# FFN, attention, FFN on eight cores: the hidden width in three chunks instead of two halves, and the weights in smaller pieces

## Chip, cores and metric

The kernel runs on the eight cores of one Trainium2 chip. Each core computes two of the sixteen batch rows, 1,024 rows of 256 numbers, and reads all the weights. The cores exchange nothing. The metric is device microseconds of the slowest core, taken as the median of several runs.

## What is computed

A layer of three steps, each added to its input: half an FFN, self-attention, and the same half FFN again. Attention has 16 heads of width 16 over 512 positions, causal, and takes the normed input as query, key and value. Each linear step of the FFN first rounds both its operands to a 4-bit grid, in blocks of 16 with a scale each.

```python
def fp4_linear(x, w):
    return jnp.einsum('bsk,nk->bsn', fp4_quant_dequant(x), fp4_quant_dequant(w))

def _L0_ffn_ref(x, w_gate, w_up, w_down):      # H, I = 256, 704
    h = jax.nn.silu(fp4_linear(x, w_gate)) * fp4_linear(x, w_up)
    return fp4_linear(h, w_down)

x = x + 0.5 * _L0_ffn_ref(_layernorm(x), w_gate, w_up, w_down)
x = x + _L0_attn_ref(_layernorm(x))
x = x + 0.5 * _L0_ffn_ref(_layernorm(x), w_gate, w_up, w_down)
```

## The kernel before

The kernel is written out by hand for five engines, and the order of the work on each is a list: `TENSOR_ORDER`, `VECTOR_ORDER`, `SCALAR_ORDER` and `GPSIMD_ORDER` name a stage and a unit (`gate_up:5`), and each engine goes through its list strictly in order. A unit waits on semaphores for its inputs and, in `wait_free`, for the unit that held its PSUM bank before. `PSUM_ORDER` has one row for each of seven banks and lists who holds it in turn; the eighth bank is scratch for small statistics. A bank is not only for matmuls: ScalarE writes rounded magnitudes there (`w_mags`, `x_mags`, `h_mags`), which VectorE reads twice.

The 1,024 rows are 8 tiles of 128 rows. Tiles 0 to 7 are the first FFN, tiles 8 to 15 the second. Operands of the matmuls are split in a high and a low part, so that each product takes three matmuls (high by high, high by low, low by high).

The weights come first. Gate and up (704 rows of 256 each) are loaded in four pieces: the first 384 rows of gate, the same of up, the remaining 320 of each (in two transfers, as the last 64 rows don't fill 128 partitions, and the rest of them is cleared). The down weights come in two pieces of 128 rows. A piece goes through `w_top` (block maxima, VectorE), `w_den` and `w_rs` (scale and reciprocal), `w_norm` (GpSimd), `w_mags` (ScalarE), `w_grid_y` and `w_grid_code` (VectorE, in two halves), `w_quant` (GpSimd), `w_turn` (TensorE transposes), `w_hi` (ScalarE), `w_sub` (TensorE) and `w_lo` (ScalarE).

x goes by pairs of tiles j through the norm (`ln_stats`, `ln_var`, `ln_pow` on GpSimd, `rstd`), `center`, `x_top`, `x_den`, `x_rc`, `x_norm`, `x_mags`, `x_grid_y`, `x_grid_code`, `x_quant`, `turn_x`, `x_hi` and `x_lo`. Then, for each tile i, `gate_up` makes one half of I (352 columns) at a time, gate in one PSUM bank and up in the next. `gate` is the silu on ScalarE, `h_mul` the product on VectorE. When both halves are there, `h_top`, `h_den`, `h_rs`, `h_norm`, `h_mags`, `h_grid_y`, `h_grid_code` and `h_quant` round the tile, `turn_h`, `h_hi`, `h_sub` and `h_lo` turn and split it, `down` multiplies it, and `add_y` adds it to x. In `down` 17 matmuls of 256 columns stand for a tile.

Attention goes by 8 groups G of four heads: `attn_stats` to `ln_apply` and `repeat` for each batch row, then `turn_q`, `q_hi`, `q_parts`, `score`, `exps` (ScalarE), `mask` (GpSimd), `pv`, `o_copy`, `turn_o`, `rsum`, `context` and `add`. A score takes two banks.

Of the kernel before, what the change touches and what calls it, by code (L numbers as in the profile page):

```python
# [24 lines left out]
P = 128  # L25
BLK = 16
# [31 lines left out]
    w_rs:1 x_grid_y:0 w_top:2 x_grid_code:0 w_top:3 w_grid_y:0 w_den:2 w_grid_y:1 w_rs:2 w_den:3
    w_grid_code:0 w_grid_code:1 w_grid_y:2 w_rs:3 w_grid_y:3 w_grid_y:4 w_grid_y:5 w_top:4 ln_var:1 x_top:1
    w_grid_code:2 w_grid_code:3 w_grid_code:4 w_grid_y:6 w_grid_code:5 w_grid_code:6 w_grid_y:7 rstd:1  # L60
    w_grid_code:7 w_den:4 ln_stats:2 x_den:1 w_rs:4 w_top:5 x_top:2 x_rc:1 w_den:5 x_lo:0 w_rs:5 w_grid_y:8
    w_grid_y:9 w_grid_code:8 w_grid_code:9 x_grid_y:1 w_grid_y:10 x_grid_code:1 w_grid_code:10 x_top:3
    h_mul:0 h_mul:1 h_top:0 h_den:0 h_rs:0 w_grid_y:11 w_grid_code:11 h_mul:2 ln_var:2 h_grid_y:0 h_grid_y:1
    h_grid_code:0 h_mul:3 x_lo:1 rstd:2 x_den:2 x_den:3 x_rc:2 h_grid_code:1 h_top:1 h_mul:4 h_den:1 h_rs:1
    x_grid_y:2 x_grid_code:2 h_mul:5 h_top:2 h_grid_y:2 h_mul:6 h_grid_code:2 h_grid_y:3 h_den:2 h_rs:2
    x_lo:2 h_grid_code:3 x_rc:3 h_mul:7 h_grid_y:4 h_top:3 h_grid_code:4 h_den:3 h_grid_y:5 h_grid_code:5
    x_grid_y:3 x_grid_code:3 h_rs:3 add_y:0 h_mul:8 h_mul:9 h_grid_y:6 h_top:4 h_den:4 h_rs:4 add_y:1
    h_grid_y:7 h_grid_code:6 h_grid_code:7 h_mul:10 h_grid_y:8 h_grid_code:8 h_grid_y:9 h_mul:11
    h_grid_code:9 x_lo:3 h_top:5 h_den:5 h_rs:5 h_mul:12 h_grid_y:10 h_grid_y:11 h_grid_code:10
    h_grid_code:11 add_y:2 h_mul:13 h_top:6 h_den:6 add_y:3 h_rs:6 attn_stats:0 attn_var:0 h_grid_y:12  # L70
    h_grid_y:13 h_grid_code:12 attn_rstd:0 h_grid_code:13 ln_apply:0 h_mul:14 h_mul:15 repeat:0 h_top:7
# [1000 lines left out]
```

## Time and profile before

| What | us |
|---|---|
| Median of 3 runs | 225.47 (225.37 to 225.77) |
| The profiled execution | 225.24 |
| Its span, first to last instruction on the slowest core | 223.5 |
| Outside the span | 1.74 |
| Spans of the eight cores | 221.3 to 223.5 |
| Busy: TensorE, VectorE, ScalarE, GpSimd | 192.0, 171.7, 144.0, 114.3 |
| First gate and up matmul starts | 31.60 |

Busy times are read against the stage they lie in, not against the span: a share is an average over stages with different limits. A matmul's recorded duration includes the part that overlaps the next one, so its cost is read from the distance between starts. An idle time counts only where the engine is the one that the rest waits for.

### The profile page before, as it was taken

What the parts mean: (1) busy time and instruction counts of PE and PEld (TensorE: products, weight loads), DVE (VectorE), ACT (ScalarE), POOL (GpSimd) and SP (SyncE); (2) the same over time, 40 slices, a digit from 0 to 9 for tenths busy, and PEclk for the clock granted to TensorE, in tenths of its full rate; (3) what the DMA queues carried; (4) which work ended last, traced back from release to release, by engine and by line L of the source; (5) the groups of instructions that cost most, each with busy time, mean ns of one, the idle gap of its engine ahead of it and who ended that gap; (6) DMA issues with size and microseconds to landing.
All of it is one profiled execution on the core that took longest, in us unless ns stands there. A gap on an engine that the chain in (4) does not pass through costs nothing.

```text
span 223.5 us, 4083 instructions; the slowest of 8 cores (221.3 to 223.5 us)
## 1 busy us (share of the span) xinstructions
PE 192.0 (86%) x1346; PEld 153.0 (68%) x1346; DVE 171.7 (77%) x421; ACT 144.0 (64%) x271; POOL 114.3 (51%) x116
## 2 busy tenths in 40 slices
PE   0015889899999987998999999998999899999985
PEld 0013659798998986884744454444699799998974
DVE  4899977999978599692789755894789999896401
ACT  3255597657737534598788799999364766464660
POOL 4479764665745442214266444759415587537200
PEclk9999999999999997999999999998899999999999
DMA  5940000000000000000000000000000000001011
GB/s 126 286 164 0 0 0 1 0 3 0 3 0 1 4 0 0 0 0 4 0 3 0 1 3 0 3 0 4 0 0 1 3 0 0 23 3 47 25 50 47
DMA packets 4036, 4.52 MB, mean 20 GB/s; under 512 B 304, under 2 KB 3760, under 8 KB 4016
## 3 DMA queue, kind: packets, MB, share of 16 engines
q1 hardware_dynamic: 4016, 4.26, 6.3%
q8 instruction: 11, 0.18, 0.3%
q14 instruction: 9, 0.07, 0.1%
HBM read 3.21 MB, written 1.05 MB: 19 GB/s over the span
## 4 chain that ended last, share of the span: by engine, by line
PE 53%; DVE 20%; issue 9%; ACT 8%; POOL 7%; DMA 1%; ACTq 0%; DVEq 0%; POOLq 0%
PE psum L814 8%; PE psum L775 5%; PE psum L740 5%; PE psum L776 5%; PE psum L743 5%; PE psum L741 5%; PE psum L801 4%; PE psum L752 4%; PE psum L778 4%; POOL h_n L544 2%; PE psum L789 2%; PE psum L687 2%; ACT area L665 2%; DVE w_max L839 2%; DVE h L927 2%
## 5 line engine op out<-in xcount | busy, mean ns | idle before, releaser
L665 ACT ACTIVATE area<-psum 128x1024 f32<-128x1024 f32 (+3 forms) x64 | 41.9, 719 | 5.8 <-PE psum L801 5.3
L740 PE MATMUL psum<-gu_hi,xT_hi 128*128 128x352 f32 x128 | 42.7, 334 | 0.8 <-ACT gu_lo L602 0.7
L741 PE MATMUL psum<-gu_lo,xT_hi 128*128 128x352 f32 x128 | 41.9, 328 | 0.0
L550 POOL TENSOR_TENSOR h_q<-h_code,h_den 128x704 f32<-128x704 bf16 x16 | 22.1, 1386 | 24.7 <-DVE h_code L958 20.3
L632 ACT ACTIVATE silu<-psum,gate_scale 128x352 f32<-128x352 f32 x32 | 17.7, 554 | 26.0 <-PE psum L743 25.8
L544 POOL TENSOR_TENSOR h_n<-h,h_rs 128x704 f32<-128x704 f32 x16 | 22.2, 1392 | 22.0 <-DVE h_rs L945 22.0
L557 POOL TENSOR_SCALAR_AFFINE_SELECT area<-area 128x512 f32<-128x512 f32 x32 | 21.9, 690 | 21.0 <-ACT area L665 21.0
L743 PE MATMUL psum<-gu_hi,xT_lo 128*128 128x352 f32 x128 | 31.5, 328 | 0.0
L775 PE MATMUL psum<-dn_hi,hT_hi 128*128 128x256 f32 x96 | 28.2, 295 | 1.0 <-ACT hT_hi L651 0.9
L776 PE MATMUL psum<-dn_lo,hT_hi 128*128 128x256 f32 x96 | 27.1, 283 | 0.0
L740 PEld LDWEIGHTS psum<-gu_hi,xT_hi 128*128 128x128 f32 x128 | 24.7, 193 | 1.9 <-DVE xT_lo L920 1.4
L741 PEld LDWEIGHTS psum<-gu_lo,xT_hi 128*128 128x128 f32 x128 | 24.8, 194 | 0.0
L814 PE MATMUL psum<-area,vext 128*32 128x512 f32 (+3 forms) x256 | 24.5, 473 | 0.3 <-ACT area L665 0.2
L927 DVE SCALAR_TENSOR_TENSOR h<-psum,gate_scale,silu 128x352 f32<-128x352 f32 x32 | 18.1, 576 | 8.1 <-ACT silu L632 7.7
L801 PEld LDWEIGHTS psum<-queryT,keyT 48*128 48x128 f32 x128 | 11.4, 183 | 18.2 <-issue 15.0
L801 PE MATMUL psum<-queryT,keyT 48*128 48x512 f32 (+3 forms) x128 | 22.7, 388 | 0.9 <-ACT area L665 0.6
L743 PEld LDWEIGHTS psum<-gu_hi,xT_lo 128*128 128x128 f32 x128 | 22.8, 192 | 0.0
L778 PE MATMUL psum<-dn_hi,hT_lo 128*128 128x256 f32 x80 | 22.7, 283 | 0.0
L1005 DVE SCALAR_TENSOR_TENSOR keyT<-qT_hi,key_lo,psum 128x512 fp32r<-128x512 f32 x16 | 11.9, 746 | 12.8 <-ACT qT_hi L657 9.0
L644 ACT ACTIVATE hT_hi<-psum 128x768 fp32r<-128x768 f32 x16 | 13.0, 814 | 11.9 <-PE psum L776 7.2
L775 PEld LDWEIGHTS psum<-dn_hi,hT_hi 128*128 128x128 f32 x96 | 18.3, 191 | 2.6 <-ACT hT_hi L651 1.9
L723 PE MATMUL psum<-ident,x_q 128*128 128x128 f32 x32 | 5.4, 294 | 15.3 <-POOL x_q L538 15.0
(109 smaller groups left out, 427.7 us busy)
## 6 DMA issues: line engine op xcount, KB each, us to landing
out<-x SPq DMA_DIRECT2D x8, 128.0 KB, 1.7
area<-in_L_ffn_w_down SPq DMA_DIRECT2D x2, 352.0 KB, 7.4
x<-in_L_attn_x SPq DMA_DIRECT2D x2, 256.0 KB, 5.5
x<-in_L_attn_x SPq DMA_DIRECT2D x1, 512.0 KB, 8.5
area<-in_L_ffn_w_gate SPq DMA_DIRECT2D x1, 384.0 KB, 5.4
area<-in_L_ffn_w_up SPq DMA_DIRECT2D x1, 384.0 KB, 6.9
area<-in_L_ffn_w_gate SPq DMA_DIRECT2D x1, 256.0 KB, 6.5
area<-in_L_ffn_w_up SPq DMA_DIRECT2D x1, 256.0 KB, 6.4
```

The lines of the kernel that those rows point to most:

```text
L544: pool.tensor_tensor(blocks(h_n[:, i % 2, :]), blocks(h[:, i % 2, :]), per_block(h_rs[:, i % 2, :], HB), ALU.mult).then_inc(q["h_norm"], 1)
L550: pool.tensor_tensor(blocks(h_q[:, i % 2, :]), blocks(h_code[:, i % 2, :]), per_block(h_den[:, i % 2, :], HB), ALU.mult).then_inc(q["h_qua ...
L665: act.activation(prob[kt][:, 2 * hp:2 * hp + 2, :], two_banks("score", n)[:, :, 0:S - kt * P], ACT.Exp, scale=float(HD) ** -0.5).then_inc( ...
L740: pe.matmul(o, hi[:, k, :], gu_hi[:, k, col:col + HALF], start=(k == 0), stop=False)
L741: pe.matmul(o, hi[:, k, :], gu_lo[:, k, col:col + HALF], start=False, stop=False)
L743: mm = pe.matmul(o, lo[:, k, :], gu_hi[:, k, col:col + HALF], start=False, stop=(k == KD - 1))
L775: pe.matmul(y, hi[:, k, :], dn_hi[:, k, :], start=(k == 0), stop=False)
L776: mm = pe.matmul(y, hi[:, k, :], dn_lo[:, k, :], start=False, stop=(k == NI - 1))
L778: pe.matmul(y, lo[:, k, :], dn_hi[:, k, :], start=False, stop=False)
L801: mm = pe.matmul(two_banks("score", n)[:, hh, 0:S - kt * P], keyT[rows, G % 2, hp, kt * P:(kt + 1) * P], queryT[rows, G % 2, hp, kt * P:S] ...
L814: mm = pe.matmul(attn_o(G)[32 * j:32 * j + 32, kt * P:S], vext[:, G // NG, kt, GH * (G % NG) + j, :], prob[kt][:, j, :], start=(kt == 0), ...
L927: dve.scalar_tensor_tensor(out=h[:, i % 2, c * HALF:(c + 1) * HALF], in0=two_banks("gate_up", n)[:, 1, 0:HALF], scalar=gate_factor(i), in1 ...
```

## The change

The hidden width I = 704 goes in three chunks of 240, 240 and 224 instead of two halves of 352. In the prepared weights the columns of gate and up of a chunk lie side by side, so that one matmul makes both: `gate_up` has 6 matmuls of 480 or 448 columns per chunk, in one PSUM bank, instead of 12 of 352 per half in two. `gate` and `h_mul` run once per chunk, so 48 times each instead of 32. There are three silu buffers instead of two.

The gate and up weights come in six pieces, gate and up of each chunk in turn, of 120 (or 112) partitions with two rows each, 512 columns. A piece is one transfer and needs no clearing. `w_mags`, `w_grid_y` and `w_grid_code` take such a piece in one instruction, `w_turn` in one bank, with four transposes. `gate_up` of tile 0 waits for the two pieces of its chunk only. The down pieces are as before, numbered 6 and 7. The order of the loads on SP is: x's first pair, two weight pieces, x's second pair, the other six pieces, the rest of x.

All four order lists and the bank list are new. `ln_pow:0` also waits for the constants.

```diff
+    CHUNK = (240, 240, 224)
+    NC = len(CHUNK)
+    def chunk_of(n):
+        i, c = divmod(n, NC)
+        return i, c, CHUNK[0] * c, CHUNK[c]
...
-        silu = sb("silu", [P, 2, HALF])
+        silu = sb("silu", [P, NC, CHUNK[0]])
...
-        W = 6
-        WCOLS = [HT * D] * 4 + [I] * 2
+        ND = 2 * NC
+        W = ND + 2
+        W_ROWS = [CHUNK[w // 2] // 2 for w in range(ND)] + [P] * 2
+        WCOLS = [2 * D] * ND + [I] * 2
...
+            if group == 0:
+                pool.wait_ge(const_ready, 3)
...
+                if w < ND:
+                    first = CHUNK[0] * (w // 2)
+                    sp.dma_start(w_rows(w), (wg_dram, wu_dram)[w % 2][first:first + CHUNK[w // 2], :]
+                                 .rearrange("(t p) k -> p t k", t=2)).then_inc(w_loaded[w], 16)
...
-                act.activation(silu[:, n % 2, :], bank("gate_up", n)[:, 0:HALF], ACT.Silu,
-                               scale=gate_factor(tile_half(n)[0])).then_inc(q["silu"], 1)
+                act.activation(silu[:, n % NC, 0:cols], bank("gate_up", n)[:, 0:cols], ACT.Silu,
+                               scale=gate_factor(i)).then_inc(q["silu"], 1)
...
             def gate_up(n):
...
-                if n < 4:
-                    pe.wait_ge(wsem["lo"], 4 * (c + 1))
+                if i == 0:
+                    pe.wait_ge(wsem["lo"], 2 * (c + 1))
...
                 for k in range(KD):
-                    for o, col in ((gate, gc), (up, uc)):
-                        pe.matmul(o, hi[:, k, :], gu_hi[:, k, col:col + HALF], start=(k == 0), stop=False)
-                        pe.matmul(o, hi[:, k, :], gu_lo[:, k, col:col + HALF], start=False, stop=False)
-                    for o, col in ((gate, gc), (up, uc)):
-                        mm = pe.matmul(o, lo[:, k, :], gu_hi[:, k, col:col + HALF], start=False,
-                                       stop=(k == KD - 1))
+                    pe.matmul(both, hi[:, k, :], gu_hi[:, k, w], start=(k == 0), stop=False)
+                    pe.matmul(both, hi[:, k, :], gu_lo[:, k, w], start=False, stop=False)
+                    mm = pe.matmul(both, lo[:, k, :], gu_hi[:, k, w], start=False, stop=(k == KD - 1))
...
-            for w in (2, 3):
-                dve.memset(w_rows(w)[IR:P, HT - 1, :], 0.0).then_inc(wsem["cleared"], 1)
```

Of the orders, the parts that the prediction walks through. TensorE at the head, in the passage to attention, at the end of attention and at the end:

```diff
-    turn_x:0 w_turn:0 w_turn:1 w_sub:0 w_sub:1 w_turn:2 w_turn:3 w_turn:4 w_turn:5 w_sub:2 w_sub:3 w_sub:4
-    w_sub:5 w_turn:6 w_turn:7 w_sub:6 w_sub:7 gate_up:0 gate_up:1 w_turn:8 w_turn:9 gate_up:2 w_sub:8
+    w_turn:0 w_sub:0 w_turn:1 w_sub:1 w_turn:2 w_turn:3 w_sub:2 w_turn:4 w_sub:3 w_turn:5 w_sub:4 w_sub:5
+    turn_x:0 gate_up:0 gate_up:1 gate_up:2 gate_up:3 turn_x:1 gate_up:4 gate_up:5 w_turn:6 w_turn:7
...
-    turn_x:3 turn_h:2 turn_h:3 h_sub:2 gate_up:12 down:2 h_sub:3 gate_up:13 down:3 gate_up:14 gate_up:15
-    turn_h:4 h_sub:4 turn_h:5 turn_h:6 down:4 turn_q:0 h_sub:5 turn_q:1 turn_q:2 h_sub:6 down:5 score:0
-    down:6 turn_q:3 score:1 score:2 score:3 turn_h:7 pv:0 score:4 score:5 pv:1 h_sub:7 turn_q:4 score:6 pv:2
+    gate_up:15 gate_up:16 turn_x:3 turn_h:2 turn_h:3 gate_up:17 h_sub:2 h_sub:3 gate_up:18 down:2 down:3
+    gate_up:19 gate_up:20 turn_h:4 turn_h:5 gate_up:21 h_sub:4 h_sub:5 gate_up:22 gate_up:23 down:4 down:5
+    turn_q:0 turn_h:6 turn_q:1 turn_q:2 h_sub:6 turn_q:3 score:0 score:1 down:6 turn_q:4 score:2 score:3
+    score:4 score:5 score:6 score:7 score:8 pv:0 pv:1 score:9 score:10 pv:2 turn_q:5 pv:3 score:11 score:12
...
-    score:62 score:63 pv:28 pv:29 pv:30 pv:31 turn_x:4 turn_o:7 turn_x:5 gate_up:16 gate_up:17 gate_up:18
+    pv:26 score:60 score:61 pv:27 score:62 pv:28 turn_o:5 pv:29 score:63 pv:30 turn_o:6 turn_x:4 pv:31
+    turn_x:5 turn_o:7 gate_up:24 gate_up:25 gate_up:26 gate_up:27 gate_up:28 gate_up:29 gate_up:30
...
-    gate_up:30 gate_up:31 down:9 turn_h:11 turn_h:12 down:10 h_sub:11 turn_h:13 h_sub:12 down:11 down:12
+    gate_up:44 gate_up:45 gate_up:46 turn_h:10 gate_up:47 h_sub:10 turn_h:11 down:9 down:10 turn_h:12
+    h_sub:11 turn_h:13 h_sub:12 down:11 down:12 h_sub:13 turn_h:14 turn_h:15 down:13 h_sub:14 h_sub:15
```

VectorE at the head and at the end:

```diff
-    ln_stats:0 ln_var:0 x_top:0 rstd:0 x_den:0 w_top:0 x_rc:0 w_den:0 w_top:1 w_rs:0 w_den:1 ln_stats:1
+    ln_stats:0 ln_var:0 w_top:0 x_top:0 w_den:0 w_rs:0 rstd:0 w_top:1 x_den:0 ln_stats:1 w_grid_y:0 w_top:2
...
+    h_grid_code:26 h_den:14 h_rs:14 h_grid_y:27 h_mul:47 h_top:15 add_y:9 h_grid_code:27 h_grid_y:28
+    h_grid_y:29 add_y:10 h_grid_code:28 h_den:15 h_rs:15 h_grid_code:29 h_grid_y:30 h_grid_y:31
```

## Rows read from the trace of the kernel before

**Rows 1.** the page, busy time, share of the span and instructions of each engine

```profile
PE 192.0 (86%) x1346; PEld 153.0 (68%) x1346; DVE 171.7 (77%) x421; ACT 144.0 (64%) x271; POOL 114.3 (51%) x116
```

**Rows 2.** spans and granted clock of all cores (us, share of full clock)

```profile
core 3: 223.5 us, clock 0.984
```

**Rows 3.** busy time by stretch: from:to and length, then each engine's us, clock, DMA

```profile
31.57:82.75 51.18, 49.87 (x322) 47.81 (x322) 42.98 (x104) 32.01 (x68) 28.63 (x23) 1.00 0.01 1
82.75:92.00 9.25, 7.02 (x44) 6.32 (x42) 8.19 (x20) 3.27 (x6) 2.75 (x3) 0.82 0.00 0
92.00:104.00 12.00, 10.73 (x87) 8.01 (x84) 8.27 (x15) 11.29 (x18) 3.02 (x4) 1.00 0.01 2
...
128.00:160.70 32.70, 31.42 (x270) 15.80 (x266) 22.34 (x53) 27.46 (x48) 19.79 (x28) 0.95 0.01 2
160.70:176.80 16.10, 16.03 (x100) 15.81 (x100) 15.39 (x45) 10.05 (x19) 7.72 (x7) 1.00 0.00 1
176.80:205.00 28.20, 27.03 (x190) 26.30 (x190) 25.87 (x58) 16.05 (x32) 17.35 (x14) 1.00 0.03 10
205.00:221.40 16.40, 14.76 (x113) 13.36 (x111) 4.23 (x10) 8.67 (x16) 2.87 (x3) 1.00 0.12 41
```

**Rows 4.** timeline of the head: start, us, engine, line, operation, out<-in

```profile
4.17 0.75 DVE L429 BATCH_NORM_STATS2 ffn_norm_bn<-x 128x6 f32<-128x256 f32 x2 [0.39 <-DMA x<-in_L_attn_x]
...
6.78 0.16 DVE L456 TENSOR_TENSOR psum<-psum,ffn_norm_guess 128x2 f32<-128x2 f32 x1
...
7.95 0.95 DVE L839 TENSOR_REDUCE w_max<-area 128x48 f32<-128x768 f32 x1
...
10.51 2.95 POOL L515 TENSOR_TENSOR area<-area,w_rs 128x768 f32<-128x768 f32 x2 [0.22 <-DVE w_rs L850]
...
25.37 1.49 POOL L520 TENSOR_TENSOR area<-area,w_den 128x768 f32<-128x768 bf16 x1 [0.71 <-DVE area L860]
...
30.20 0.68 DVE L920 TENSOR_TENSOR xT_lo<-psum,xT_hi 128x512 fp32r<-128x512 f32 x1
...
31.60 0.63 PE L740 MATMUL psum<-gu_hi,xT_hi 128*128 128x352 f32 x1 [0.72 <-ACT gu_lo L602]
```

**Rows 5.** timeline, TensorE, two unbroken runs of matmuls

```profile
72.65 0.28 PE L775 MATMUL psum<-dn_hi,hT_hi 128*128 128x256 f32 x1
...
74.55 0.28 PE L776 MATMUL psum<-dn_lo,hT_hi 128*128 128x256 f32 x1
...
162.00 0.32 PE L741 MATMUL psum<-gu_lo,xT_hi 128*128 128x352 f32 x1
...
175.44 0.32 PE L741 MATMUL psum<-gu_lo,xT_hi 128*128 128x352 f32 x1
```

**Rows 6.** groups of instructions by line and shape, VectorE: busy us, mean ns

```profile
L927 DVE SCALAR_TENSOR_TENSOR h<-psum,gate_scale,silu 128x352 f32<-128x352 f32 x32 | 18.1, 576 | 8.1 <-ACT silu L632 7.7 <-POOL h_n L544 0.2
...
L950 DVE SCALAR_TENSOR_TENSOR h_y<-psum,h_n 128x352 f32<-128x352 f32 x32 | 15.7, 515 | 3.3 <-ACT psum L639 3.2
...
L909 DVE SCALAR_TENSOR_TENSOR x_y<-psum,x_n 128x512 f32<-128x512 f32 x8 | 5.3, 669 | 1.0 <-ACT psum L620 1.0
```

**Rows 7.** timelines of TensorE, VectorE and ScalarE, first FFN to attention

```profile
83.63 0.74 PE L752 MATMUL psum<-ident,h_q 128*128 128x128 f32 x5 [0.67 <-issue]
...
86.65 1.19 PE L752 MATMUL psum<-ident,h_q 128*128 128x128 f32 x5 [0.66 <-DVE h L927]
...
83.01 0.51 DVE L958 SCALAR_TENSOR_TENSOR h_code<-psum,h_y 128x352 bf16<-128x352 f32 x1
...
85.93 1.07 DVE L927 SCALAR_TENSOR_TENSOR h<-psum,gate_scale,silu 128x352 f32<-128x352 f32 x2
...
98.28 1.03 ACT L665 ACTIVATE area<-psum 128x1024 f32<-128x1024 f32 x1
```

**Rows 8.** timelines of GpSimd and TensorE near the end

```profile
210.34 1.39 POOL L550 TENSOR_TENSOR h_q<-h_code,h_den 128x704 f32<-128x704 bf16 x1 [3.86 <-DVE h_code L958]
...
211.89 0.71 PE L752 MATMUL psum<-ident,h_q 128*128 128x128 f32 x5
```

More of the change, by code:

```diff
@@ L55 @@
+    down:14 down:15
 """
 VECTOR_ORDER = """
-    ln_stats:0 ln_var:0 x_top:0 rstd:0 x_den:0 w_top:0 x_rc:0 w_den:0 w_top:1 w_rs:0 w_den:1 ln_stats:1
[L58 to L71, printed above, removed]
@@ L119 @@
[L119 to L122 removed]
+    ones:0 consts:0 ln_pow:0 w_norm:0 w_norm:1 w_norm:2 w_quant:0 w_norm:3 w_norm:4 w_quant:1 w_norm:5
+    x_norm:0 w_quant:2 w_quant:3 w_quant:4 w_quant:5 x_quant:0 ln_pow:1 w_norm:6 x_norm:1 ln_pow:2 w_norm:7
@@ new lines @@
+    w_turn:1 w_turn:5 w_mags:8 gate_up:7 w_turn:8 turn_h:0 h_mags:5 gate_up:13 h_mags:8 gate_up:18
+    gate_up:20 h_mags:12 down:4 turn_q:1 down:6 score:3 score:6 pv:0 turn_q:6 down:7 score:24 score:27
+    score:30 turn_o:1 turn_q:10 score:41 score:43 turn_q:14 score:52 score:55 score:58 score:61 turn_o:5
+    gate_up:25 h_mags:17 gate_up:33 h_mags:20 gate_up:40 gate_up:43 turn_h:10 h_mags:28 turn_h:13 down:15
+    """,
+    """
+    w_mags:4 turn_x:0 w_mags:9 h_mags:1 h_mags:2 turn_h:0 h_mags:4 gate_up:12 turn_x:3 h_mags:9 turn_h:4
@@ new lines @@
+    score:25 score:28 score:31 score:32 score:34 score:36 score:38 turn_q:12 pv:20 pv:24 turn_x:4 gate_up:27
+    gate_up:32 gate_up:36 gate_up:42 gate_up:46 down:9 turn_h:12 turn_h:15
+    """,
+    """
+    w_turn:0 w_turn:3 x_mags:1 gate_up:3 w_turn:6 h_mags:3 turn_h:1 h_mags:6 gate_up:15 turn_h:2 down:3
+    gate_up:21 turn_h:6 score:1 score:4 score:7 score:9 score:11 score:13 score:14 score:15 score:16
+    score:18 score:20 score:22 score:25 score:28 score:31 score:32 score:34 score:36 score:38 pv:16 score:45
@@ new lines @@
+    score:47 score:49 score:51 score:54 score:57 score:60 pv:28 gate_up:26 gate_up:31 gate_up:35 h_mags:21
+    gate_up:41 h_mags:24 h_mags:26 h_mags:27 turn_h:12 down:12 turn_h:15
+    """,
+    """
+    w_mags:2 w_turn:2 w_mags:7 turn_x:1 w_turn:7 gate_up:10 turn_h:1 down:1 turn_h:3 gate_up:19 gate_up:22
+    turn_q:2 turn_q:4 h_mags:15 score:12 turn_h:7 score:17 score:19 score:21 score:23 score:26 score:29
+    turn_q:9 score:33 score:35 score:37 score:39 score:40 score:42 score:44 score:45 score:47 score:49
@@ new lines @@
+    gate_up:29 turn_h:8 h_mags:19 down:8 turn_x:7 turn_h:9 h_mags:25 turn_h:11 h_mags:30 turn_h:14
+    """,
+    """
+    w_mags:0 w_mags:5 w_mags:6 gate_up:2 gate_up:5 h_mags:0 w_turn:9 gate_up:11 x_mags:3 gate_up:17 down:2
+    turn_h:5 down:5 score:0 score:2 score:5 score:8 score:10 turn_o:0 turn_q:7 pv:8 turn_o:2 turn_o:3
+    turn_q:13 score:46 score:48 score:50 score:53 score:56 score:59 score:62 score:63 turn_x:5 gate_up:30
+    gate_up:34 gate_up:38 h_mags:22 gate_up:44 gate_up:47 h_mags:29 down:11 turn_h:14
```

322 lines of the change are left out of this document (149 added, 173 removed).

## The prediction

> **What bounds the kernel now.** I read the page's busy times first: TensorE 86% of the span, VectorE 77%, the others far behind [rows 1]. Then the cores: the slowest, which sets the time, spans 223.5 us at a mean granted clock of 0.984 [rows 2]. Then busy time by stage, because the share is an average [rows 3]. There are four stages. Before 31.6 us the weights are quantized, and TensorE's first gate and up matmul starts only at 31.60 [rows 4]. From then on TensorE is the bound: 49.87 of 51.18 us in the first FFN, 31.42 of 32.70 in the second half of attention, 16.03 of 16.10 and 27.03 of 28.20 in the second FFN. It idles in two places: the passage from the first FFN to attention (7.02 busy of 9.25, then 10.73 of 12.00) and the end (14.76 of 16.40). In the passage the granted clock is also only 0.82 [rows 3]. VectorE has slack in the first FFN (42.98 of 51.18) and hardly any in the second (15.39 of 16.10, 25.87 of 28.20). So three things can move the time: when TensorE starts, how much TensorE work there is, and how long it stands still later. The sum is made against the profiled execution, 225.24 us (span 223.5 and 1.74 around it); the median of the runs is 225.47, so I add 0.23 at the end.
>
> **Gate and up matmuls.** Before, a tile takes 24 matmuls of 352 columns (2 halves, 2 contraction blocks, 6 each). After, it takes 18: twelve of 480 and six of 448. Columns are equal, 8,448 per tile. Starts far apart in an unbroken run show the price. From 162.00 to 175.44 there are 84 gate and up matmuls, 0.160 us each; from 72.65 to 74.55 there are 16 of a down projection, 256 columns and 0.119 us each [rows 5]. That is 0.041/96 = 0.43 ns per column, nearly the 2.4 GHz level (0.417), and a part that does not depend on the columns: 0.009 us by this slope, 0.013 by the level itself. Six matmuls fewer on each of 16 tiles save 96 x 0.009 to 0.013 = 0.9 to 1.2 us, on TensorE's path nearly throughout. I take 1.1; the bounds are 0, if time went by columns alone, and 1.3.
> The Trainium skill, TensorE: Matmul & The Clock Gate, section "Wait — 56ns, not 53.3ns?", gives about 2.5 ns as the fixed cost of a warm matmul, and by that the saving would be 0.24 us. The starts above disagree with it by a factor of four or five, and the rows decide here.
>
> **The head.** Before, VectorE takes the first weight maximum at 7.95 us, behind the statistics and the inverse deviation of x's first pair, and works almost without a pause until x_lo:0 at 30.20 [rows 4]. That is 22.25 us, of which I take 1.0 as waiting. The order after puts w_top:0 right behind ln_var:0, as soon as its 240 KB are there. x's first pair had landed at 4.17, and the 384 KB weight piece queued behind it by 7.95 at the latest [rows 4]; I take 5.8 for the smaller piece, halfway. The VectorE work up to x_lo:0 has the same 3,072 columns per pass over gate and up. It gains the inverse deviation of group 0 (five short instructions from 6.78 to about 7.8 [rows 4]), two maxima and three small steps, and it drops four grid instructions: 21.25 + 1.0 + 0.4 = 22.7, and 5.8 + 22.7 = 28.5. GpSimd is no later. It has 12 passes of 512 columns (about 1.0 each, from 2.95 us for two of 768 [rows 4]) and x's two, and can start its long run at about 12.6, after the second reciprocal: 12.6 + 13 x 1.05 = 26.3. The last is the chain behind w_quant:5 (about 25.6). Four transposes, the copy w_hi:5, w_sub:5 and then turn_x:0, which now stands behind all six pieces, x_hi:0 and x_lo:0 follow it. Before, 4.7 us passed from the end of the last piece's w_quant (25.37 + 1.49) to the first gate and up matmul [rows 4]; with turn_x:0 and its two followers at the end instead of the beginning I take 5.3. So the first gate and up matmul starts at 30.9 instead of 31.6: 0.7 us gained. Bounds: 2.0 gained (VectorE's 28.5 plus one x_lo) and 1.5 lost (every early wait on a landing adds up). The two memsets and the two 64-row loads that go take nothing from this path, and SP's queue only gets shorter by them. The wait that ln_pow:0 gains costs nothing, as the constants are written ahead of it on the same queue.
> In the Trainium skill, DMA: Bandwidth & Descriptors, section "Why a DMA increments its semaphore by 16 and not by 1", a transfer uses the largest count up to 16 that divides its slowest dimension, so the 120-partition pieces would run on 15 engines and the 112- and 128-partition ones on 16. That speaks against the new size, by an estimate of a fifteenth of the landing, about 0.1 us on the first piece; no row shows the engines one by one.
>
> **The passage to attention.** Before, TensorE idles 2.23 + 1.27 = 3.5 us between 82.75 and 104 [rows 3]. A granted clock of 0.82 over 9.25 us is 2 x 0.18 x 9.25 = 3.3 us at the 1.2 GHz level, which loses half, 1.7. Together 5.2 us. The cause is PSUM. turn_h:4 starts at 83.63 right after the h_code that frees its bank (83.01 + 0.51), and turn_h:5 at 86.65 waits for the two h_mul at 85.93, because a half of gate and up holds two banks [rows 7]. After, a chunk holds one bank. turn_h:4 and turn_h:5 stand ahead of gate_up:21, their banks were last lent to tiles 4 and 5, and behind them TensorE has three chunks (3 x 1.25) and two down projections (2 x 17 x 0.12) to run while VectorE takes tile 6 and the attention's statistics. I walked the queues from down:2 by durations of before. down:4 waits some 0.5 us for h_code:12, score:1 about 0.8 for q_parts:1, and pv:0 about 1.4 for exps:6, because nine scores now run ahead of it and ScalarE makes them one at a time (1.03 us [rows 7]). Behind down:4 stand down:5 and turn_q:0, which ScalarE's q_hi:0 waits for; behind pv:0 stand pv:1 and scores 9 and 10, hence the next exponentials. That leaves 2.7 of the 5.2, a gain of 2.5. Bounds: 0, if ScalarE's exponentials set the pace from their first on, and 4.0.
>
> **The attention itself** has the same instructions in another order. TensorE is full there, so I take 0. Near its end the slow core loses time again, at a granted clock of 0.95 over that stretch [rows 3]; after, the last pv are spread among the scores, which could give back up to 1.0. I take none and keep it for the range.
>
> **VectorE and ScalarE.** h_mul and the silu become three per tile instead of two. VectorE needs 576 ns for 352 columns. From 515 ns at 352 and 669 at 512 for a like instruction it pays 0.96 ns per column, so 240 columns cost 0.47 and 224 cost 0.45: 1.39 against 1.15 per tile, 0.24 more by duration [rows 6]. Two in a row start only 0.49 apart (1.07 - 0.58 [rows 7]), so 0.13 more by spacing. In the first FFN VectorE's 8.2 us of idle time hide 8 x 0.24 = 1.9; without that cover this would be the price. In the second FFN 0.71 + 2.33 = 3.0 us of idle time stand against 1.0 to 1.9 more, and the end has no slack: the last h_quant ends at 210.34 + 1.39 = 211.73, and the turn_h that needs it starts at 211.89 [rows 8]. After, VectorE's h_den:15 also stands behind add_y:10, hence behind down:10. From the last chunk's end h_sub:10, turn_h:11, down:9 and down:10 take 5.1 us and the chain to h_quant:15 another 7, where TensorE's own work in front of turn_h:15 is 12.2: just in time, again. I take half of the larger price, 0.7 us lost, with 0 and 3.3 as bounds (the larger being the 1.9 and the tail's delay of about 1.4). ScalarE's sixteen added instructions lie beside TensorE's work, since it is busy 16.05 of 28.20 [rows 3].
>
> **Sum.** -0.7 - 1.1 - 2.5 + 0 + 0.7 = -3.6. 225.24 - 3.6 = 221.64; with the 0.23, **221.9 us**.
>
> **Rivals.** (a) The passage gives nothing: ScalarE sets the pace once the exponentials begin, and TensorE's lead is spent waiting for banks. It is 11.29 of 12.00 us busy there [rows 3], which speaks for it; that it has 27.46 of 32.70 later speaks against it. 221.9 + 2.5 = 224.4. (b) The matmul saving isn't there, because time goes by columns, or by a fixed part of a fifth of what I took: 221.9 + 0.9 to 1.1 = 222.9. The equal spacing of 84 matmuls speaks against it. (The second is what the Trainium skill's section named above would make of it.) (c) **VectorE becomes the bound** of both FFNs, and the time ends above that of before. Place: the chain from h_mul to h_quant; price: 16 x 0.24 = 3.8 us, all on the path, and TensorE's pauses behind it bring the low clock as in the passage (1.7) and keep the passage's 2.5. That is 225.47 - 0.7 - 1.1 + 3.8 + 1.7 = 229.2, or 227.5 with the clock kept. It decides once the added work exceeds what VectorE can pull out of its idle time in the second FFN, 3.0 us, part of which is waiting that a new order cannot fill (2.7 us more lie behind the last down projections). (d) The new orders only trade places: each stall that goes comes back at another bank, and 225.2 comes out.
>
> **How the numbers follow.** Forecast 0.48, (a) 0.20, (b) 0.10, (c) 0.14, (d) 0.08. The measurement can tell about 0.2% from no change, 0.45 us, so faster means below 225.0. That holds for the forecast and (b), for nearly all of (a) and a little of (d): 0.77. Slower is (c) and a little of (d): 0.15; the same, 0.08. The range runs from 219.0 (head and passage at their good ends and no clock loss) to 226.0 (takes in (a), (d) and the cheap end of (c)). Some 2 in 10 stay outside, most of it above.
>
> **What would show it.** The head: the first gate and up matmul near 30.9, with x_lo:0 as its releaser. The matmuls: starts 0.21 apart for 480 columns. The passage: TensorE's idle time down to some 2.7 us and the granted clock of the slowest core near 1.0. VectorE: its busy time up by 2 to 4 us, and in the second FFN TensorE's waits on h_mul or h_code below 1 us. The prediction is wrong if TensorE waits for x_lo or h_quant in every tile, if the first start is later than 32, or if the low clock shows up at a new place.

## The result, and the profile after

The changed kernel takes 228.96 us (228.72 to 229.22) against 225.42 us (224.75 to 225.77) for the kernel before on the same chips. The ratio is 1.0157, with an interval of 1.0125 to 1.0189. It is slower by 1.6%, and outside the range that was stated. (Ratios here leave disturbed runs out, so they need not equal the quotient of two medians.)

The page first, span and busy times, then TensorE and its granted clock in 40 slices; and the spans and granted clocks of all cores, where [rows 2] had 223.5 us at 0.984 for the slowest:

```profile
span 227.4 us, 3958 instructions; the slowest of 8 cores (219.2 to 227.4 us)
PE 196.4 (86%) x1248; PEld 143.1 (63%) x1248; DVE 175.7 (77%) x437; ACT 147.4 (65%) x281; POOL 115.0 (51%) x120
...
PE   0015889998999998789998999999999999999985
...
PEclk9999969999999999958999799955799999999999
...
core 0: 227.4 us, clock 0.940
core 1: 221.4 us, clock 0.968
core 2: 226.1 us, clock 0.955
core 3: 221.5 us, clock 0.985
...
core 6: 219.2 us, clock 0.984
```

The same program takes 219.2 us on core 6 and 227.4 on core 0, and the spans follow the clocks. At the 1.2 GHz level half of the clock is missing, so a mean of 0.940 on core 0 is 2 x 0.060 x 227.4 = 27.3 us at that level; on core 6 it is 7.0: 20.3 us more at the lower level, 8.2 us more span. Where it lies shows in busy time by stretch (columns as in [rows 3]), core 0 and then core 6:

```profile
core 0: us, PE busy (x) PEld busy (x) DVE busy (x) ACT busy (x) POOL busy (x), PEclk, DMA share, GB/s
...
81.50:90.70 9.20, 8.23 (x62) 7.13 (x60) 9.16 (x18) 4.49 (x9) 1.77 (x1) 1.00 0.01 2
...
96.00:104.00 8.00, 7.15 (x38) 2.57 (x38) 3.41 (x6) 6.06 (x11) 2.51 (x4) 0.60 0.01 2
...
120.00:129.00 9.00, 7.94 (x62) 3.58 (x62) 7.35 (x13) 5.38 (x10) 3.77 (x5) 0.81 0.01 3
129.00:148.00 19.00, 18.30 (x162) 8.90 (x154) 14.89 (x32) 16.67 (x29) 7.95 (x13) 1.00 0.00 1
148.00:162.00 14.00, 13.80 (x76) 4.93 (x76) 5.57 (x18) 9.05 (x15) 8.41 (x11) 0.53 0.01 2
```
```profile
core 6: us, PE busy (x) PEld busy (x) DVE busy (x) ACT busy (x) POOL busy (x), PEclk, DMA share, GB/s
...
96.00:104.00 8.00, 7.36 (x52) 2.98 (x52) 3.75 (x7) 6.60 (x12) 3.02 (x5) 0.79 0.01 2
...
120.00:129.00 9.00, 7.93 (x72) 3.89 (x72) 6.40 (x11) 5.89 (x11) 4.21 (x6) 1.00 0.00 0
129.00:148.00 19.00, 18.11 (x152) 9.10 (x150) 15.98 (x40) 17.53 (x33) 9.95 (x16) 1.00 0.01 1
148.00:156.10 8.10, 7.73 (x78) 3.39 (x79) 4.37 (x10) 5.85 (x11) 6.49 (x9) 1.00 0.01 2
```

The busy share hides the loss: core 0 is 13.80 of 14.00 us busy in a stretch at a clock of 0.53. What TensorE did before the first fall, in the timeline of core 0:

```profile
90.73 0.49 PE L811 MATMUL psum<-queryT,keyT 48*128 48x512 f32 x2 [0.56 <-DVE queryT L1011]
92.00 0.51 PE L811 MATMUL psum<-queryT,keyT 48*128 48x512 f32 x2 [0.77 <-DVE queryT L1011]
...
96.04 0.39 PE L811 MATMUL psum<-queryT,keyT 48*128 48x256 f32 x2 [0.29 <-ACT area L678]
96.74 0.38 PE L811 MATMUL psum<-queryT,keyT 48*128 48x256 f32 x2 [0.32 <-ACT area L678]
97.44 0.33 PE L811 MATMUL psum<-queryT,keyT 48*128 48x128 f32 x2 [0.32 <-ACT area L678]
97.93 1.28 PE L811 MATMUL psum<-queryT,keyT 48*128 48x128 f32 x4 [0.16 <-ACT area L678]
99.15 1.91 PE L824 MATMUL psum<-area,vext 128*32 128x512 f32 x5
```

Scores wait for `q_parts`, then score by score for an exponential that frees a bank, because nine scores run ahead of pv:0. The two matmuls of a score take 0.33 us for 128 columns (97.44) and 0.49 for 512 (90.73); one score of each kind, in the line at 97.93, takes 1.28. Before the second fall, turn_q:8 waits 0.84 us for `repeat:1`. Before the third the longest wait is one of 0.42 us, at 148.06. Core 6 has the same two waits, at 122.64 and 144.65, and no fall behind either. The wait of turn_q:8, core 0 and then core 6:

```profile
124.45 1.52 PE L799 MATMUL psum<-ident,area 128*128 128x128 f32 x8 [0.84 <-DVE area L998]
```
```profile
122.64 1.09 PE L799 MATMUL psum<-ident,area 128*128 128x128 f32 x8 [0.84 <-DVE area L998]
```

Five of the eight cores (0, 1, 5, 6 and 7) also have a fall of 3.4 us at 29 us, where the first FFN's matmuls begin (the 6 in the row of PEclk); before has none there. It costs nothing that the stages show: from the first gate and up matmul to score:0, core 0 with it and core 2 without it take 61.3 us each.

The time by stage, from the first starts of `gate_up` in each FFN and the last pv in the timelines. "No fall" is a core whose mean clock is 0.999 or more, and rounding can leave a column 0.1 off its span:

| us | before, slowest | before, core 1 (no fall) | after, slowest | after, core 6 |
|---|---|---|---|---|
| first gate and up matmul | 31.6 | 31.4 | 29.4 | 28.9 |
| from there to the last pv | 126.9 | 124.2 | 135.0 | 127.2 |
| to FFN2's first gate and up | 2.3 | 3.0 | 1.7 | 1.7 |
| to the end | 62.8 | 62.8 | 61.3 | 61.3 |
| span | 223.5 | 221.3 | 227.4 | 219.2 |

Everything outside the second line gained: 2.2 + 0.6 + 1.4 = 4.2 (before rounding). The second line lost 8.1. (The bound between the second and the third line suits the new order badly: turn_x:4 stands ahead of its last pv, and behind that of before.)

### The profile page after: what moved, and what is told of

Read it like the earlier page. It is cut to its first block, busy times and chain, and to the rows that moved or that the text cites. A ratio compares the mean times of both kernels' runs of the same rounds, so it can differ in the third digit from the quotient of the medians.

```text
span 227.4 us, 3958 instructions; the slowest of 8 cores (219.2 to 227.4 us)
## 1 busy us (share of the span) xinstructions
PE 196.4 (86%) x1248; PEld 143.1 (63%) x1248; DVE 175.7 (77%) x437; ACT 147.4 (65%) x281; POOL 115.0 (51%) x120
## 4 chain that ended last, share of the span: by engine, by line
PE 30%; DVE 26%; POOL 16%; issue 15%; ACT 7%; DMA 3%; SPq 1%; POOLq 0%; DVEq 0%; ACTq 0%
PE psum L824 10%; PE psum L811 6%; POOL h_q L565 5%; POOL h_n L559 5%; ACT area L678 3%; DVE h L933 3%; DMA x<-in_L_attn_x 3%; DVE area L998 3%; PE psum L799 2%; PE psum L785 2%; PE psum L832 2%; DVE h_code L964 2%; DVE h_max L939 2%; PE psum L786 2%; POOL x_q L553 2%
## 5 line engine op out<-in xcount | busy, mean ns | idle before, releaser
L752 PE MATMUL psum<-gu_hi,xT_hi 128*128 128x480 f32 (+1 forms) x96 | 38.1, 397 | 1.6 <-DVE xT_lo L926 1.4
L753 PE MATMUL psum<-gu_lo,xT_hi 128*128 128x480 f32 (+1 forms) x96 | 36.6, 382 | 0.0
L754 PE MATMUL psum<-gu_hi,xT_lo 128*128 128x480 f32 (+1 forms) x96 | 36.4, 380 | 0.0
L645 ACT ACTIVATE silu<-psum,gate_scale 128x240 f32<-128x240 f32 (+1 forms) x48 | 21.6, 454 | 18.6 <-PE psum L754 17.3
L752 PEld LDWEIGHTS psum<-gu_hi,xT_hi 128*128 128x128 f32 x96 | 18.4, 192 | 5.6 <-DVE xT_lo L926 2.0
L933 DVE SCALAR_TENSOR_TENSOR h<-psum,gate_scale,silu 128x240 f32<-128x240 f32 (+1 forms) x48 | 20.7, 454 | 1.4 <-ACT silu L645 0.6
L956 DVE SCALAR_TENSOR_TENSOR h_y<-psum,h_n 128x352 f32<-128x352 f32 x32 | 15.6, 514 | 7.3 <-ACT psum L652 7.3
L701 PE MATMUL psum<-ident,area 120*128 120x120 f32 (+1 forms) x24 | 5.8, 391 | 16.9 <-POOL area L535 16.8
L753 PEld LDWEIGHTS psum<-gu_lo,xT_hi 128*128 128x128 f32 x96 | 18.5, 193 | 2.0
L786 PEld LDWEIGHTS psum<-dn_lo,hT_hi 128*128 128x128 f32 x96 | 18.0, 188 | 0.0
```

Of the source, the lines that this page charges most:

```text
L752: pe.matmul(both, hi[:, k, :], gu_hi[:, k, w], start=(k == 0), stop=False)
L753: pe.matmul(both, hi[:, k, :], gu_lo[:, k, w], start=False, stop=False)
L754: mm = pe.matmul(both, lo[:, k, :], gu_hi[:, k, w], start=False, stop=(k == KD - 1))
L786: mm = pe.matmul(y, hi[:, k, :], dn_lo[:, k, :], start=False, stop=(k == NI - 1))
L933: dve.scalar_tensor_tensor(out=h[:, i % 2, first:first + cols], in0=bank("gate_up", n)[:, cols:2 * cols], scalar=gate_factor(i), in1=silu[ ...
```

## Experiments

Theory A: the gains came, and the new order of the attention gives them back, because TensorE's granted clock falls where that order makes it wait. Rivals: B, the order is slower by its waits alone; C, VectorE's added instructions; D, the falls come from the denser FFN or by chance; E, the kind of work sets the clock, waits or not. To count falls I read the granted clock in windows of 1 us on all cores, in one execution of each kernel. Cores of eight on which a fall begins in a stretch, and how many us the falls of the last one last:

| kernel | 85 to 95 | 96 to 111 | 118 to 130 | 143 to 160 |
|---|---|---|---|---|
| before | 4 | 0 | 0 | 4 (3 us) |
| after | 3 | 8 | 5 | 6 (7 to 14) |
| e8: before, three pv later | 6 | 8 | 0 | 5 (3) |
| e6: after, 9 matmuls in waits | 0 | 2 | 1 | 4 (7 to 14) |
| e14: after, 4 in one wait | 3 | 3 | 4 | 2 (7) |
| e11: e6 and 3 more | 0 | 6 | 2 | 2 (14) |
| e12: e6 and 7 more | 0 | 6 | 1 | 0 |
| e9: e6 and 13 more | 0 | 0 | 1 | 0 |
| e5: after, part of before's attention | 7 | 0 | 0 | 8 (10 to 17) |
| e13: after, before's attention | 8 | 0 | 0 | 2 (3) |

The fall at 29 us is left out; after's variants have it on some cores too. Which cores fall changes from execution to execution, the amount much less: the mean clock of the eight cores is 0.958 to 0.966 in all five recorded runs of after, and 0.984 to 0.998 in those of before, of 224.2 to 226.3 us, that ran beside the experiments. That speaks against chance. The row of e14 is its fastest execution of ten, so it counts few falls.

**One trait of the order, put into the kernel before (e8).**

```diff
-score:3 turn_h:7 pv:0 score:4 score:5 pv:1 h_sub:7 turn_q:4 score:6 pv:2 score:7 score:8 turn_q:5
+score:3 turn_h:7 score:4 score:5 h_sub:7 turn_q:4 score:6 score:7 score:8 pv:0 pv:1 pv:2 turn_q:5
```

> The kernel before with pv:0, pv:1 and pv:2 moved behind score:8, as after has them. Theory A: TensorE waits for ScalarE ahead of scores 4 to 8, and most cores get a fall of the clock near 100 us that before has not: 227 to 230 us. Rival E, or the place of pv:0 of no weight: 225 to 226.5 us, falls as in before.

229.18 us, ratio 1.0161 (1.0140 to 1.0183). Busy time in one stretch, core 1 of before, then core 1 of this kernel:

```profile
100.00:108.00 8.00, 7.85 (x66) 4.28 (x67) 2.67 (x5) 7.38 (x13) 2.55 (x4) 1.00 0.00 1
```
```profile
100.00:108.00 8.00, 6.44 (x32) 3.37 (x34) 2.81 (x4) 6.01 (x11) 3.33 (x5) 0.72 0.01 3
```

Three units moved cost as much as the whole change did, with before's head, weights and halves. TensorE issues half the matmuls in these 8 us (in part because scores of two matmuls stand where pv of eight stood), at a clock of 0.72, and all eight cores show the fall. C and D can't explain it, nor can E in its strict form, as the work is the same. B has a part in it: core 2 has one fall, of 6.8 us, and takes 131.0 us from the first gate and up matmul of FFN1 to that of FFN2, where before's core 3, with two falls of 3.4 us, takes 129.2. By an estimate from these two, some 1.8 of the 3.5 us that the slowest core lost are waits, and the rest is the clock.

**Matmuls that nobody reads, into the waits (e3, e4, e6, e14).** The first kernel puts 32 (its expectation says 34) into a PSUM bank of their own, for which the small statistics had to go to SBUF. The second is its control, that move alone.

```diff
+def warm(n):
+    for _ in range(n):
+        pe.matmul(psum[:, 7, :], neg_ident[:, :], gu_hi[:, 0, 0:512], start=True, stop=True)
...
-            return psum[:, SCRATCH, scratch_at - n:scratch_at]
+            return sb(f"scratch{scratch_at}", [P, n])[:, :]
```

> The kernel after with the small statistics in SBUF, and in the bank that this frees matmuls that nobody reads (0.22 us each at full clock) ahead of the places where TensorE waits before its clock falls: 15 between score:0 and pv:0, 4 before turn_q:8, 15 between score:50 and score:62. Theory A (short waits set off the falls): the granted clock stays near 1.0 in the attention on all cores; the fillers cost 0 to 5 us where they don't fit into waits, so 219 to 225 us against 229. Rivals B and C: the fillers take away no cost and add up to 5 us: 229 to 234 us. Rival D: the falls stay, 229 to 233 us.

> The kernel after with the small statistics in SBUF instead of a PSUM bank, nothing else: the control for the kernel with fillers. All theories: 228 to 230 us, as after.

238.32 us (1.0582, 1.0530 to 1.0635) and, for the control, 235.54 (1.0445, 1.0402 to 1.0488) where 228 to 230 were expected. Moving a few numbers to SBUF cost 6.6 us, nearly twice what I was looking for (what happens there is in the last section). So this pair says only that the clocks rose (0.971 to 1.000, against 0.941 to 0.970 in the control) and that 32 such matmuls cost more than this gave. The next kernels need no bank: the matmul goes into the one that the waiting step overwrites anyway.

```diff
 def score(n):
-    pe.wait_ge(at["q_parts"], 2 * G + hp + 1)
     wait_free(pe, "score", n)
+    fill(bank("score", n), {0: 2, 1: 3}.get(n, 0))
+    pe.wait_ge(at["q_parts"], 2 * G + hp + 1)
...
 def turn_q(m):
+    wait_free(pe, "turn_q", m)
+    fill(bank("turn_q", m), {8: 4}.get(m, 0))
     pe.wait_ge(at["repeated"], bseq + 1)
-    wait_free(pe, "turn_q", m)
```

> The kernel after with matmuls that nobody reads in the waits for data at two places, into the bank that the waiting step writes anyway: two ahead of score:0, three ahead of score:1, four ahead of turn_q:8 (0.22 us each, 2 us in all, within waits of 2.2 us). Theory A, with the waits as the trigger: the fall near 120 to 128 us goes on every core, that near 96 to 106 us becomes rarer or later, that of 145 to 160 us stays: 2 to 5 us off the slowest core, 224 to 227 us. If the waits are not the trigger (rival E: the kind of work in the attention sets the clock, with or without waits): the falls stay where they are, 229 to 230 us.

> The kernel after with the four matmuls in the wait of turn_q:8 alone. Theory A, each fall set off by the waits just before it: the fall at 120 to 128 us is gone, that at 96 to 106 us is there on nearly all cores as in after, that at 145 to 160 us too: 226.5 to 228.5 us. If the five matmuls ahead of score:0 and score:1 were what kept the clock in all the attention: falls as in after at all three places, 228.5 to 229.5 us.

e6: 226.36 us, 1.0009 (0.9977 to 1.0040). Nine added matmuls take away what the change had cost. Spans and clocks of three of its cores:

```profile
core 3: 225.2 us, clock 0.962
core 4: 218.2 us, clock 1.000
...
core 7: 218.9 us, clock 1.000
```

In the table, falls at 96 to 111 us go from eight cores to two, those at 118 to 130 from five to one; the last stretch, where nothing was filled, keeps its long falls. e14, the third place alone: 226.07 us, 1.0015 (0.9992 to 1.0038), a little better than expected, but not as theory A had it. At 118 to 130 us, where the wait was filled, four cores still fall; elsewhere falls became rarer without a change there (the mean clock of the eight cores is 0.969 to 0.979 in its ten runs, above all of after's). So a fall doesn't hang on the wait just ahead of it alone, as core 6 of after has shown already. What else decides on which core it comes stays open.

**The last stretch (e9, e12, e11, e10, e7).** Beyond e6, e9 has one such matmul ahead of each of score:3 to 8 and 47 to 53, e12 ahead of 47 to 53, e11 ahead of 51 to 53. e10 is e6 with the two edits of TensorE's order below; e7 is after with the first of them and with pv:0 to pv:2 among score:5 to score:8 (about the reverse of e8's edit, with the banks of these scores dealt anew).

```diff
-score:53 pv:24 score:54 score:55 score:56 score:57 score:58 pv:25 score:59 pv:26 score:60 score:61 pv:27 score:62
+score:53 pv:24 score:54 score:55 pv:25 score:56 score:57 pv:26 score:58 score:59 pv:27 score:60 score:61 score:62
...
-score:49 pv:23 score:50
+score:49 score:50 pv:23
```

> The kernel with matmuls in the waits ahead of score:0, score:1 and turn_q:8, and one such matmul (0.22 us) more ahead of each of score:3 to score:8 and score:47 to score:53, in the scores' own banks: 13 more, 2.9 us of TensorE's time if none of it fits into waits. Theory A: the long fall at 145 to 160 us goes too, or becomes as short as in before; the slowest core is at a granted clock of 0.98 to 1.00; undisturbed cores 218 to 221 us; 220 to 224 us against 226.4 for the kernel without these. Rival E (the kind of work sets the falls at 145 to 160 us): the long falls stay, and the fillers add 1 to 3 us: 227 to 230 us.

> The same with one matmul ahead of each of score:47 to score:53: 16 in all; against the kernel with 22 those ahead of score:3 to score:8 are left out. Theory A: the falls at 145 to 160 us stay away, those at 96 to 106 us come back on two or three cores of eight (3 to 7 us of low clock, 1.5 to 3.5 us); undisturbed cores 219.5 to 221 us; 222.5 to 225 us. If the matmuls ahead of score:3 to score:8 were what kept the clock in the later places too: long falls at 145 to 160 us, 226 to 228 us.

> The kernel with matmuls in the waits ahead of score:0 (two), score:1 (three) and turn_q:8 (four), and one more ahead of each of score:51, score:52 and score:53, where the last long fall begins: 12 in all, against 9 (226.4 us) and 22 (225.9 us). Theory A, with the price of one such matmul 0.17 us where no wait takes it in (13 more made an undisturbed core 3.7 us longer in the attention): the long falls at 145 to 160 us go or become short, undisturbed cores 218.5 to 219.5 us, falls left at 96 to 106 us on two or three cores: 221.5 to 224 us, faster than the kernel before. If three matmuls are too few to keep the clock: long falls as before them, 226 to 227.5 us.

> The kernel with matmuls in the waits ahead of score:0, score:1 and turn_q:8, and two edits of TensorE's order where the last long fall begins: pv:23 behind score:50 instead of ahead of it (it waited 0.20 us for GpSimd's mask), and pv:25 to pv:27 earlier among score:55 to score:59. No work is added. Theory A: the wait for the mask goes, the long falls at 145 to 160 us become rarer or shorter on most cores: 221 to 225 us. Rival E: long falls on as many cores as before the edit, 226 to 227 us.

> The kernel after with two edits of TensorE's order: pv:0 to pv:2 run among score:5 to score:8 instead of behind score:8, and pv:25 to pv:27 run one step earlier among score:55 to score:59. Theory A, with the waits on ScalarE ahead of scores as the trigger: the falls near 96 to 106 us and 145 to 160 us become rarer, that at 120 to 128 us stays; 222 to 227 us. Rival E: falls as in after, 228 to 230 us. If the edits make TensorE wait more for the masks: over 230 us.

e9: 225.89 us, 1.0022 (1.0006 to 1.0038), one fall left in the attention of eight cores, where 220 to 224 us were expected. e12: 225.61, 1.0015 (1.0005 to 1.0025): the last stretch has no fall, and those at 96 to 111 us are back on six cores, where two or three were expected. e11: 227.49, 1.0024 (0.9988 to 1.0061), two cores with a long fall. The same scores and pv run at full clock in e9. They do so on before's core 1 as well, without an added matmul, so the kind of work alone doesn't set the clock, and rival E falls. But an added matmul fills a wait and makes the work denser at once, and these kernels don't tell which of the two keeps the clock. The added work also costs more than its length: from score:0 to the last pv a core without a fall takes 64.7 us in e6, 66.9 in e12 and 68.4 in e9, which is 0.31 and 0.28 us for each matmul of 0.23 us (its distance to the next in an unbroken run). That eats the gain. e10: 226.77, 1.0071 (1.0052 to 1.0091); the last falls become short (3 to 7 us) but come on six cores. e7: 230.95, 1.0230 (1.0195 to 1.0266); all cores still fall at 103 to 106 us. In these two, single units moved in a full order only moved the falls.

**The order of the attention as a whole (e1, e2, e5, e13).** From the last chunks of the first FFN to the second's first matmul, the lists of the one kernel go into the other.

> The kernel after with the kernel before's order of the attention on every engine and in every bank (from down:5 to the first matmul of FFN2); head, three chunks, weight pieces and FFN2 stay those of after. Theory A (the gains of the head and the matmuls came, and the order of the attention gives them back because TensorE's granted clock falls to the 1.2 GHz level there): head -2.7 us and matmuls -1.1 us stay, the attention has the falls of before (two short ones at most on a core): 220 to 223 us. Rival C (the added VectorE instructions and the three chunks cost): 227 to 229 us, as after. Rival D (the falls in the attention follow from the denser FFN1 or come by chance, whatever the order): 226 to 229 us with three or four falls of the clock on most cores.

> The kernel before with the order of the attention of the kernel after on every engine and in every bank; head, two chunks and FFN2 stay those of before. Theory A: the slowest core gets the falls of after, 20 us more at the lower clock, 8 us: 229 to 234 us; a core with no fall is within 1 us of the undisturbed cores of before. Rival B (the new order is slower through its own waits, not through the clock): all cores longer by the same 3 to 6 us, at a granted clock like that of before. Rivals C and D: 225 to 226 us, no more falls than before.

> The kernel after with before's order of the attention from down:5 to score:46 only; the last third of the attention and the passage into FFN2 follow after's own order (the first such kernel lost 2.7 us in the passage into FFN2 and 3 to 6 us in FFN2, where the two orders meet). Theory A: the falls of the clock at 96 to 106 us and 120 to 128 us go, those of before at 85 to 95 us and of after at 145 to 160 us stay: the attention from the last matmul of FFN1 to the last pv takes 73 to 78 us on every core instead of 75 to 83, the slowest core 222 to 226 us. Rival D (falls come by chance or from FFN1): all falls stay, 227 to 230 us.

e1: 229.01 us, 1.0147 (1.0099 to 1.0195), against theory A. But among TensorE's waits (engine, line, releaser: us in total, times, longest) are two that neither kernel has, here on its core 0:

```profile
PE psum L811 <- ACT hT_hi L664: 2.8, 1, 2.8
PE psum L752 <- DVE h_code L964: 2.7, 1, 2.7
```

Both lie where the two orders meet, so e1 can't tell the order's cost from theirs. e2 has such a seam too (17.9 to 19.3 us from FFN1's last gate and up matmul to score:0, before 12.2 to 13.9): 240.46, 1.0667 (1.0628 to 1.0705), spans of 231.5 at a clock of 0.978 to 238.6 at 0.936. Between cores of one program falls go with 7 us. e5, before's order up to score:46 only: 230.84, 1.0226 (1.0185 to 1.0267); no fall begins between 96 and 143 us, where the order is before's, and those of the last third become longer. e13 is e1 with these two seams mended, on TensorE and GpSimd as shown (VectorE's add_y:5 and ln_var:4 and the bank of down:5 move along):

```diff
-gate_up:23 down:4 down:5 turn_h:6 turn_q:0 turn_q:1 turn_q:2 h_sub:6 score:0
+gate_up:23 down:4 turn_h:6 turn_q:0 turn_q:1 turn_q:2 h_sub:6 down:5 score:0
...
-ln_pow:4 x_norm:6 h_norm:8
+ln_pow:4 h_norm:8 x_norm:6
```

> The kernel after with before's order of the attention, as the first such kernel, with its two seams mended: down:5 stands behind h_sub:6 as in before (score:0 waited 2.8 us for ScalarE's hT_lo there), and h_norm:8 stands ahead of x_norm:6 as in after (FFN2 waited 2.7 us for h_code). Theory A, the order of the attention decides: the head's and the matmuls' gain stays, the falls are those of before: undisturbed cores 217 to 219.5 us, the slowest 219.5 to 222.5 us: 221 to 224 us, faster than before (225.2) by 0.5 to 2%. If the falls come with the kernel's other parts (the early head, the denser FFN1), or if the passage costs the same in any order: 225.5 to 229 us.

222.44 us (222.24 to 222.81), 0.9852 (0.9832 to 0.9872): faster than both kernels. Its slowest core's span and clock, and on that core the passage and the attention by stretch:

```profile
core 7: 220.7 us, clock 0.985
```
```profile
82.40:94.70 12.30, 9.04 (x58) 8.27 (x57) 11.49 (x21) 6.14 (x12) 3.15 (x2) 0.86 0.00 1
94.70:155.00 60.30, 57.97 (x507) 30.61 (x506) 42.95 (x100) 52.60 (x88) 32.20 (x45) 1.00 0.01 1
```

The attention runs at full clock on this core. Its stages are 30.5, 124.5, 4.4 and 61.3 us: the second line of the table is before's again, the gains of head and second FFN stay. The way into FFN2 is 2.1 us longer than before, a seam that stayed. The passage still loses what it lost before (3.26 us idle, clock 0.86), now on all eight cores instead of four.

## Why the prediction was wrong

The step that failed first of all is "The attention itself ... I take 0"; the gains of the passage and of the matmuls failed too, and VectorE's loss. I forecast the new order by counting TensorE's waits, and took the granted clock as something that could only get better. The prediction listed a low clock at a new place as what would refute it, but a price for one stands only in rival (c), 1.7 us behind VectorE's waits in the FFNs. That (c)'s 229.2 lies next to the measured 228.96 is luck: neither its cause nor its place was there.

**The clock in the attention.** Forecast 0, bounds 0 to -1.0. Measured: on the slowest core 27.3 us at the lower level (3.4 of them at the head) against 7.2 before (2 x 0.016 x 223.5), and 8.1 us more from the first gate and up matmul to the last pv. e8 shows that one trait of the order suffices for a fall on all eight cores, e13 that without the order the loss is gone. I had seen the trait: the nine scores ahead of pv:0 and their waits stand in my walk, priced at 1.4 us. That the order brings the falls, and the falls the time, is shown; that its waits are what sets a fall off is not, as the same waits pass on core 6 without one.

**The passage, -2.5.** Not there at the last pv, as rival (a) had it. The stretch before score:0 did get its clock of 1.00 on core 0 (81.50 to 90.70, above; 0.82 before [rows 3]), and score:0 starts 61.3 us behind the first gate and up matmul instead of 64.9 (63.8 on before's core 1). But the next scores wait 1.9 us (the five waits from 92.00 to 97.93, above), and at pv:8, where both orders have run the same units but one score, even e6's core 4, which has no fall at all, is level with before's core 1: 85.7 and 85.9 us. From the first gate and up matmul of FFN1 to that of FFN2 these two take 128.3 and 127.1, and the nine added matmuls, about 2.1 us, can account for that. So over the whole attention the waits of the new order alone, rival B, cost at most 1.2 us on a core without falls. Nor can these runs tell how much of the 2.5 would have stayed without the falls: before's slowest core takes 129.2.

**The matmuls, -1.1.** Not there, as rival (b) had it. A tile of 18 matmuls, between the same place of two tiles of after:

```profile
170.01 0.38 PE L752 MATMUL psum<-gu_hi,xT_hi 128*128 128x480 f32 x1
...
173.86 0.38 PE L752 MATMUL psum<-gu_hi,xT_hi 128*128 128x480 f32 x1
```

3.85 us, where 24 x 0.160 = 3.84 before [rows 5]. Time goes by columns (0.455 ns each in both). My 1.1 us would have made it 3.77. My fixed part of 9 to 13 ns came from setting a down projection beside a gate and up matmul, two kinds with other operands. The Trainium skill, TensorE: Matmul & The Clock Gate, section "Wait — 56ns, not 53.3ns?", has about 2.5 ns, an estimate of 0.24 us for all 96 and of 3.83 us for a tile; I overruled it, and the trace agrees with it better than with me, though 3.85 can't tell 2.5 ns from nothing.

**The head, -0.7.** Too small: -2.2 on the slowest core, -2.7 on core 6, past the good end of -2.0. The releaser is x_lo:0, as forecast. Timelines of after, for the lines that [rows 4] show of before:

```profile
5.06 0.68 DVE L847 TENSOR_REDUCE w_max<-area 120x32 f32<-120x512 f32 x1
...
21.19 4.15 POOL L535 TENSOR_TENSOR area<-area,w_den 120x512 f32<-120x512 bf16 x4
...
29.44 0.77 PE L752 MATMUL psum<-gu_hi,xT_hi 128*128 128x480 f32 x1 [1.41 <-DVE xT_lo L926]
```

The first weight maximum starts at 5.06 (I took 5.8), w_quant:5 ends at 25.34 (25.6), and 4.1 us follow (5.3 taken).

**VectorE, +0.7.** Not there, and rival (c) fell. VectorE's busy time did rise by 4.0 us, and the h_mul have the durations I took (0.47 and 0.45; [rows 6] had 576 ns for 352 columns). Groups by line and shape of after:

```profile
L933 DVE SCALAR_TENSOR_TENSOR h<-psum,gate_scale,silu 128x240 f32<-128x240 f32 x32 | 14.1, 459 | 1.0 <-ACT silu L645 0.6 <-POOL h_n L559 0.2
...
L933 DVE SCALAR_TENSOR_TENSOR h<-psum,gate_scale,silu 128x224 f32<-128x224 f32 x16 | 7.1, 444 | 0.4
```

But TensorE doesn't wait longer for them. In the second FFN, by stretch, core 3 of before and core 0 of after, first its gate and up stretch, then to the end:

```profile
160.80:198.80 38.00, 36.83 (x238) 35.92 (x239) 35.64 (x88) 23.88 (x46) 21.28 (x18) 1.00 0.01 5
...
160.80:223.50 62.70, 57.79 (x400) 55.44 (x400) 45.38 (x110) 34.67 (x66) 27.94 (x22) 1.00 0.05 18
```
```profile
166.10:202.30 36.20, 36.17 (x189) 31.60 (x189) 34.96 (x92) 23.32 (x50) 20.17 (x17) 1.00 0.02 5
...
166.10:227.40 61.30, 57.56 (x353) 51.08 (x352) 46.73 (x119) 36.22 (x74) 28.84 (x23) 1.00 0.06 18
```

TensorE's idle time in the first stretch goes from 1.17 to 0.03 us; its waits for hT_hi from the first matmul to the end go from 2.0 us in four to 0.9 in two. Which part of the change does that, chunk, bank or order, no run here tells.

Head -2.2, to the last pv +8.1, into FFN2 -0.6, FFN2 -1.4: +3.9, from 223.5 to 227.4. That e13's 222.44 lies near the forecast of 221.9 is chance, as the terms differ: more from the head and something from FFN2, nothing from matmuls and passage, 2.1 lost on the way into FFN2.

## What to carry to other kernels

Where TensorE alternates between long dense runs and short dependent steps, price a new order twice: by the length of its waits, and by a fall of the granted clock that may come with them (8.2 us of span for 20.3 us at the lower level here). With many cores the slowest sets the time, so a fall that comes on some cores counts as if it came on all. A fixed cost per instruction is to be read from two shapes of the same instruction, and an experiment that needs a second edit needs that edit alone as its control.
